# A fused embedding, attention and feed-forward kernel: the causal mask and the maximum of the second attention change engines, and its stages a new order

### What does this kernel compute?

```python
def _layernorm(x, axis=-1, eps=1e-05):
    m = jnp.mean(x, axis=axis, keepdims=True)
    v = jnp.var(x, axis=axis, keepdims=True)
    return (x - m) / jnp.sqrt(v + eps)

def _L1_attn_ref(x_q, w_q, w_k, w_v, w_o):      # 16 heads of 64
    q = jnp.einsum('ntc,hdc->nhtd', x_q, w_q)
    k = jnp.einsum('ntc,hdc->nhtd', x_q, w_k)
    v = jnp.einsum('ntc,hdc->nhtd', x_q, w_v)
    a = jnp.einsum('nhtd,nhsd->nhts', q, k) / math.sqrt(q.shape[3])
    t = a.shape[2]
    causal_forbidden = jnp.arange(t)[:, None] < jnp.arange(t)[None, :]
    a = jnp.where(causal_forbidden[None, None], -jnp.inf, a)
    a = jax.nn.softmax(a, axis=3)
    y = jnp.einsum('nhts,nhsd->nthd', a, v).reshape(a.shape[0], t, -1)
    return y @ w_o

h = h + _L0_attn_ref(_layernorm(h, axis=-1), ...)   # 16 heads of 16
h = h + _L0_ffn_ref(_layernorm(h, axis=-1), ...)    # experts
h = h + _L1_attn_ref(_layernorm(h, axis=-1), L1_attn_w_q, L1_attn_w_k, L1_attn_w_v, L1_attn_w_o)
h = h + _L1_ffn_ref(_layernorm(h, axis=-1), ...)    # quantized feed-forward
```

### What was edited?

In the second attention alone, the mask matmuls go. VectorE adds the mask to the scores as it moves them from psS to E, and then takes the maximum from E into one of four tiles instead of two. GpSimd subtracts the maximum in E in place. TensorE may write the next scores when the masked copy is done. The stages stand in a new order on every engine, and with them the uses of the banks. In every layer norm, the first attention's and the others' too, the row operation becomes a tensor_scalar with two scalars for each row in place of a scalar_tensor_tensor with one of them broadcast to a tensor, and it walks each row of 256 in crossed order: element 0, 128, 1, 129 and so on.

```diff
@@ -324,6 +324,11 @@
     eng.wait_ge(c["made"], 1)
 
 
+def crossed(rows):
+
+    return rows.rearrange("p (a b) -> p b a", a=2)
+
+
 class Norm:
 
 
@@ -359,8 +364,8 @@
     def rows(self, dve, q, dst, ready):
         dve.wait_ge(self.rstd_done, q.val(1, 1))
         for s in range(2):
-            dve.scalar_tensor_tensor(dst(s), rows_of(self.H, q, s), self.mv[0:S, s, 0:1],
-                                     self.rstd[0:S, s:s + 1].to_broadcast([S, D]), ALU.subtract, ALU.mult).then_inc(ready, 1)
+            dve.tensor_scalar(crossed(dst(s)), crossed(rows_of(self.H, q, s)), self.mv[0:S, s, 0:1],
+                              self.rstd[0:S, s:s + 1], ALU.subtract, ALU.mult).then_inc(ready, 1)
 
 
 def attention(nc, name, H, c, w, HD, sb, psum, sem, final=None, late=None, room=None, words=None):
@@ -391,7 +396,7 @@
         E = [sb(name + f"E{k}", [P, 8, S], F32) for k in range(DUOS)]
     else:
         E = [room[:, k * 8 * S:(k + 1) * 8 * S].rearrange("p (h k) -> p h k", h=8) for k in range(DUOS)]
-    rmax = [sb(name + f"rmax{k}", [P, 8], F32) for k in range(2)]
+    rmax = [sb(name + f"rmax{k}", [P, 8], F32) for k in range(2 if twin else DUOS)]
     rsum = [sb(name + f"rsum{k}", [P, 8], F32) for k in range(DUOS)]
     rinv = [sb(name + f"rinv{k}", [P, 8], F32) for k in range(DUOS)]
     pT = [sb(name + f"pT{k}", [P, 8, S], F32) for k in range(2)]
@@ -406,6 +411,7 @@
 
     xn_done = sem(name + "xn_done")
     scores_done, max_done, sub_done, exp_done = (sem(name + n) for n in ("scores_done", "max_done", "sub_done", "exp_done"))
+    masked_done = None if twin else sem(name + "masked_done")
     inv_done, scaled, turned, pT_done = (sem(name + n) for n in ("inv_done", "scaled", "turned", "pT_done"))
     filled = [sem(name + f"filled{k}") for k in range(NBANK)]
     copied = [sem(name + f"copied{k}") for k in range(NBANK)]
@@ -423,8 +429,9 @@
                  ("qk", 3), ("proj", 1)]
         BACK = [("oT", 0), ("oT", 1), ("oT", 2), ("oT", 3), ("proj", 0), ("proj", 1)]
     else:
-        ORDER = [("v", 0), ("v", 1), ("v", 2), ("oT", 1), ("v", 3), ("xT", 0), ("xT", 1), ("proj", 0), ("qk", 0), ("qk", 1), ("oT", 2),
-                 ("qk", 2), ("qk", 3), ("oT", 3), ("qk", 4), ("qk", 5), ("proj", 1), ("qk", 6), ("qk", 7), ("oT", 0)]
+        ORDER = [("v", 0), ("oT", 1), ("v", 1), ("v", 2), ("v", 3), ("xT", 0), ("proj", 0), ("xT", 1), ("oT", 2),
+                 ("qk", 0), ("qk", 1), ("qk", 2), ("oT", 3), ("qk", 3), ("qk", 4), ("qk", 5), ("qk", 6), ("proj", 1),
+                 ("qk", 7), ("oT", 0)]
         BACK = [("oT", 1), ("oT", 2), ("oT", 3), ("proj", 0), ("proj", 1)]
 
     def listed(*stages):
@@ -506,8 +513,8 @@
                 if d == 0:
                     wait_copied(pe, (before(p), ("qk", QK_USES - 1) if p.first or not twin else ("proj", 1)))
                 if not (p.first and d == 0):
-                    pe.wait_ge(sub_done, p.val(DUOS, d))
-                for e in range(2):
+                    pe.wait_ge(sub_done if twin else masked_done, p.val(DUOS, d))
+                for e in range(2 if twin else 0):
                     pe.matmul(psS[0:S, 4 * e:4 * e + 4, 0:S], identb[0:S, 0:S], mask[0:S], start=True, stop=False,
                               skip_group_check=True)
                 high, low = qkT[p.p0 % 2]
@@ -517,7 +524,8 @@
                         for e in range(2):
                             tile, row = head_place(i, 2 * (d % 2) + e)
                             m = pe.matmul(psS[0:S, 4 * e + i, 0:S], a[row:row + ROW, tile, s], b[row:row + ROW, QT + tile, s],
-                                          start=False, stop=(i == 3 and n == len(passes) - 1), skip_group_check=True)
+                                          start=(n == 0 and not twin),
+                                          stop=(n == len(passes) - 1 and (i == 3 or not twin)), skip_group_check=True)
                 m.then_inc(scores_done, 1)
 
             def turn(p, d, back=False):
@@ -628,32 +636,32 @@
 
             def slot64(p):
                 shared(p, "v", 0)
+                scores(p, 0)
+                shared(p, "oT", 1)
                 shared(p, "v", 1)
-                scores(p, 0)
+                turn(p, 2, back=True)
                 shared(p, "v", 2)
-                shared(p, "oT", 1)
                 shared(p, "v", 3)
                 scores(p, 1)
                 shared(p, "xT", 0)
-                turn(p, 2, back=True)
+                shared(p, "proj", 0)
                 shared(p, "xT", 1)
-                shared(p, "proj", 0)
+                shared(p, "oT", 2)
+                turn(p, 3, back=True)
+                scores(p, 2)
                 shared(p, "qk", 0)
                 shared(p, "qk", 1)
-                shared(p, "oT", 2)
-                turn(p, 3, back=True)
+                scores(p, 3)
                 shared(p, "qk", 2)
-                scores(p, 2)
+                turn(p, 0)
+                shared(p, "oT", 3)
                 shared(p, "qk", 3)
-                shared(p, "oT", 3)
                 shared(p, "qk", 4)
-                scores(p, 3)
                 shared(p, "qk", 5)
-                turn(p, 0)
+                shared(p, "qk", 6)
                 shared(p, "proj", 1)
+                shared(p, "qk", 7)
                 turn(p, 1)
-                shared(p, "qk", 6)
-                shared(p, "qk", 7)
                 shared(p, "oT", 0)
 
             slot = slot16 if twin else slot64
@@ -747,31 +755,31 @@
 
             def slot64(p):
                 copy_out(p, "v", 0)
+                copy_out(p, "oT", 1)
                 copy_out(p, "v", 1)
+                pT_copy(p, 2, back=True)
                 copy_out(p, "v", 2)
-                copy_out(p, "oT", 1)
+                copy_out(p, "v", 3)
                 exps(p, 0)
-                copy_out(p, "v", 3)
                 copy_out(p, "xT", 0)
-                pT_copy(p, 2, back=True)
                 copy_out(p, "xT", 1)
+                exps(p, 1)
+                copy_out(p, "oT", 2)
+                pT_copy(p, 3, back=True)
                 copy_out(p, "qk", 0)
                 copy_out(p, "qk", 1)
-                copy_out(p, "oT", 2)
-                pT_copy(p, 3, back=True)
-                exps(p, 1)
                 copy_out(p, "qk", 2)
                 copy_out(p, "oT", 3)
+                pT_copy(p, 0)
                 copy_out(p, "qk", 3)
-                exps(p, 2)
-                pT_copy(p, 0)
                 copy_out(p, "qk", 4)
                 copy_out(p, "qk", 5)
+                copy_out(p, "qk", 6)
+                exps(p, 2)
+                copy_out(p, "qk", 7)
+                pT_copy(p, 1)
+                copy_out(p, "oT", 0)
                 exps(p, 3)
-                copy_out(p, "qk", 6)
-                copy_out(p, "qk", 7)
-                copy_out(p, "oT", 0)
-                pT_copy(p, 1)
 
             slot = slot16 if twin else slot64
             run_slots(act, slot)
@@ -787,6 +795,13 @@
                 pool.tensor_tensor(E[d][0:S], E[d][0:S], rinv[d][0:S, :].unsqueeze(2).to_broadcast([S, 8, S]),
                                    ALU.mult).then_inc(scaled, 1)
 
+            def subtract(p, d):
+                if twin or ended(p):
+                    return
+                pool.wait_ge(max_done, p.val(DUOS, d + 1))
+                pool.tensor_tensor(E[d][0:S], E[d][0:S], rmax[d][0:S, :].unsqueeze(2).to_broadcast([S, 8, S]),
+                                   ALU.subtract).then_inc(sub_done, 1)
+
             def gather(p, n):
                 b = EARLY + 2 * p.p0 + n
                 if words and p.i is None and b < B:
@@ -802,13 +817,17 @@
             def slot(p):
                 if not (p.last or ended(p)):
                     norm.root(pool, p.shift(1))
+                subtract(p, 0)
                 scale_rows(p, 3, back=True)
+                subtract(p, 1)
                 scale_rows(p, 0)
                 gathered(p)
                 gather(p, 0)
                 if late and not ended(p):
                     split.low(pool, p, late["split"])
+                subtract(p, 2)
                 scale_rows(p, 1)
+                subtract(p, 3)
                 if final and not p.first:
                     final["norm"].root(pool, p.shift(-1))
                 scale_rows(p, 2)
@@ -822,8 +841,19 @@
             def largest(p, d):
                 if ended(p):
                     return
+                if twin:
+                    dve.wait_ge(scores_done, p.val(DUOS, d + 1))
+                    dve.tensor_reduce(rmax[d % 2][0:S, :], psS[0:S, :, 0:S], AX.X, ALU.max).then_inc(max_done, 1)
+                else:
+                    dve.wait_ge(masked_done, p.val(DUOS, d + 1))
+                    dve.tensor_reduce(rmax[d][0:S, :], E[d][0:S], AX.X, ALU.max).then_inc(max_done, 1)
+
+            def mask_scores(p, d):
+                if ended(p):
+                    return
                 dve.wait_ge(scores_done, p.val(DUOS, d + 1))
```

(31 more changed lines are left out.)

### Where does the old version spend its time?

The page is one execution under the profiler, slowest core; times in us unless marked ns, Lnnn a source line. Parts: engine busy times, 40 slices in busy tenths (PEclk is TensorE's granted clock), DMA queues, the critical chain, the costliest instruction groups (busy, mean ns, idle before and its releaser), DMA issues. The chain is left out here.

```text
span 1523.1 us, 40569 instructions
## 1 busy us (share of the span) xinstructions
PE 1393.5 (91%) x14490; PEld 1191.2 (78%) x14490; DVE 1048.6 (69%) x2357; ACT 991.0 (65%) x3470; POOL 474.1 (31%) x534
## 2 busy tenths in 40 slices
PE   6599999998689999999988999999999999856768
PEld 5488888886589999999987888888888888745545
DVE  2488888885677877777755677677677676545576
ACT  2399999997356454445455767677777677735554
POOL 4155555444212121212201232222222222335435
PEclk9799999998799999999998999999999999977765
DMA  8111111000100000000000000000000000000002
GB/s 228 41 38 35 36 36 36 28 28 1 75 15 8 14 14 7 14 7 14 7 2 1 2 1 0 0 0 0 0 0 0 0 0 0 2 1 0 0 28 71
DMA packets 17853, 29.93 MB, mean 20 GB/s; under 512 B 3816, under 2 KB 8648, under 8 KB 17672
## 3 DMA queue, kind: packets, MB, share of 16 engines
q1 hardware_dynamic: 16264, 26.72, 5.9%
q0 software_dynamic: 1536, 2.53, 0.6%
HBM read 24.27 MB, written 3.74 MB: 18 GB/s over the span
## 5 line engine op out<-in xcount | busy, mean ns | idle before, releaser
L1199 ACT ACTIVATE f_silu<-f_psD 128x228 f32<-128x228 f32 x256 | 92.3, 361 | 175.9 <-PE f_psD L277 174.6
L787 POOL TENSOR_TENSOR a_E<-a_E,a_rinv 114x912 f32<-114x912 f32 x64 | 109.4, 1710 | 285.3 <-DVE a_rinv L840 285.3
L826 DVE TENSOR_REDUCE a_rmax<-a_psS 114x8 f32<-114x912 f32 x128 | 141.5, 1106 | 74.2 <-PE a_psS L519 71.4
L714 ACT ACTIVATE a_E<-a_E,a_exp_scale 114x114 f32<-114x114 f32 x512 | 191.6, 383 | 0.7 <-DVE a_E L832 0.7
L860 DVE TENSOR_TENSOR a_qkT_low<-a_psM,a_qkT_high 128x456 f16<-128x456 f32 (+1 forms) x192 | 118.7, 625 | 62.8 <-ACT a_qkT_high L680 53.2
L1329 DVE TENSOR_TENSOR f_hid<-f_silu,f_psW 128x228 f32<-128x228 f32 x256 | 99.7, 389 | 85.0 <-ACT f_silu L1199 68.0
L787 POOL TENSOR_TENSOR f_x<-f_x,a_rinv 114x912 f32<-114x912 f32 x64 | 108.7, 1709 | 118.5 <-DVE a_rinv L840 118.5
L714 ACT ACTIVATE f_x<-f_x 114x114 f32<-114x114 f32 x512 | 144.1, 289 | 0.0
L275 PE MATMUL f_psU<-f_late_high,f_hid_high 128*114 128x256 bf16 x512 | 142.2, 278 | 1.0 <-DVE H L1349 0.2
L275 PE MATMUL a_psM<-a_xT_high,a_late_high 128*128 128x228 f16 x512 | 136.8, 267 | 3.6 <-DVE a_xT_low L860 3.6
L277 PE MATMUL f_psU<-f_late_high,f_hid_low 128*114 128x256 bf16 x512 | 139.8, 273 | 0.0
(11 more groups left out here) (255 smaller groups left out, 4305.6 us busy)
## 6 DMA issues: line engine op xcount, KB each, us to landing
a_next_piece<-f_late_dram SPq DMA_DIRECT2D x16, 256.0 KB, 2.7
a_after_piece<-a_late_dram SPq DMA_DIRECT2D x16, 256.0 KB, 2.9
f_next_piece<-a_late_dram SPq DMA_DIRECT2D x16, 256.0 KB, 2.6
out_dram<-H SPq DMA_DIRECT2D x32, 114.0 KB
f_x<-patches_dram SPq DMA_DIRECT2D x9, 384.0 KB, 10.5
H<-tok_rows SPq DMA_DIRECT2D x36, 32.0 KB, 4.0
raw_a_qk<-a_qk_dram SPq DMA_DIRECT2D x1, 1024.0 KB, 13.5
tok_W<-tok_W_dram SPq DMA_DIRECT2D x1, 768.0 KB, 4.5
```

The costliest lines, as they stand in the source:

```text
L714: m = act.activation(E[d][0:S, n, :], E[d][0:S, n, :], ACT.Exp, scale=scale, accum_out=rsum[d][0:S, n:n + 1])
L787: pool.tensor_tensor(E[d][0:S], E[d][0:S], rinv[d][0:S, :].unsqueeze(2).to_broadcast([S, 8, S]), ALU.mult).then_inc(scaled, 1)
L826: dve.tensor_reduce(rmax[d % 2][0:S, :], psS[0:S, :, 0:S], AX.X, ALU.max).then_inc(max_done, 1)
L1199: act.activation(act_s[j % 2][:].rearrange("p s k -> p (s k)"), psD[j % 2][:, 0:PAIR], ACT.Silu).then_inc(silu_done, 1)
```

### How long did it take before?

| | before |
|---|---|
| median of three runs | 1519.54 us (1519.28 to 1519.69) |
| profiled execution, its own time | 1526.43 us |
| its span | 1523.1 us |
| granted TensorE clock, mean | 0.937 |
| PE busy | 1393.5 us (91%) |
| DVE busy | 1048.6 us (69%) |
| ACT busy | 991.0 us (65%) |
| POOL busy | 474.1 us (31%) |

### What happened to the run time?

Slower: a run takes 3.3% more time than it did.

The changed kernel takes 1572.13 us (median of four, 1567.93 to 1575.88) against 1519.62 us for the kernel before: 1.033 times as long, 95% interval 1.0307 to 1.0352. The forecast was 1501 us, faster. The profiled span went from 1523.1 to 1566.8 us.

A forecast was written before the change was run, and what follows sets the result against it. The prediction took TensorE to set the pace in the second attention, 32.70 us a pair. A gain of 22 us, less 3 at the end and 1 for waits, left 18 us, or 1501 us, range 1492 to 1512.

The forecast's parts named there:

- What TensorE loses with the mask: Second attention, TensorE: dropping two mask matmuls per group of eight heads saves 0.35 us, 22 us over 64 groups (16 to 30).
- VectorE's new passes as dear as the old: Second attention, VectorE: the two new passes over each group take near the old 1105 and 1103 ns.
- GpSimd is no new limit: Second attention, GpSimd: four subtractions add 6.8 us to 8.5, 15.4 us of some 31 a pair, so no new limit.
- Off the path: VectorE's crossed row operation, reading one large tensor instead of two, takes about 0.5 us against 1017 ns, off the path.
- The end of the stage: End of the second attention: nothing covers the chain and ScalarE reaches the last exponentials later, losing some 3 us.
- The small waits in the loop: Loop of the second attention: an allowance of 1 us more in all for small waits.
- The way to the other side: Second attention: ScalarE copies value banks late, TensorE waits 2.5 us a pair for bank or scaled rows; 1541 us; slower 0.08.

### Why was the prediction wrong?

The change was to free TensorE of the mask and give GpSimd the subtraction. The forecast was 1501 us; the kernel took 1572.13 us against 1519.62.

**The main cause.** VectorE's row operation of the layer norm, 256 elements a partition, stands still while GpSimd runs a pass over the attention weights, and the change put two such passes (1.71 and 1.80 us) right behind the inverse root that releases it. The two row operations of a pair took 3.68 us instead of 1.97, TensorE waited 3.3 us for them in every pair but the first, and behind most of these waits it ran at 1.2 GHz for 3.4 or 6.8 us. With GpSimd's first subtraction held until the rows were written, and nothing else changed, the rows took 0.89 us, a pair 31.88 us instead of 36.03, and the kernel 1509.22 us, 0.9883 of the kernel before, measured beside it. This one overlap turned a gain of 1.2% into a loss of 3.3%.

**What TensorE loses with the mask: right.** The forecast took 0.35 us for each of 64 groups, 22 us. In the changed kernel the scores start 0.31 us behind the last matmul ahead of them (1059.72 to 1060.03), where a pass of that width takes 0.22 us; before it was 0.57 against 0.10. That is 0.38 us a group. By the time of a pair it is the same: with GpSimd's subtraction held until the rows were written a pair took 31.88 us; less the 0.66 us that TensorE still waits there (0.48 for the rows and 0.18 behind them) that is 31.2 us against 32.71 before, so 1.5 us a pair or 24 us.

**VectorE's new passes as dear as the old: right.** 1101 and 1100 ns, against 1105 and 1103.

**"GpSimd is no new limit": the step that failed.** The forecast added up GpSimd's busy time, 8.5 and 6.8 us of some 31. That sum was right (about 15 us a pair in the run with the held subtraction), and it answered the wrong question: what counted was when GpSimd runs. The trace of before held the sign: there the row operation took 1017 ns for one tile and 477 ns for the other, with the same size and form. The forecast blamed the form (two large tensors instead of one), expected 0.5 us from the new one and put it off the path. The timeline of before says otherwise. VectorE:

```profile
1011.70 1.97 DVE L362 SCALAR_TENSOR_TENSOR a_xn<-H,a_mv,a_rstd 114x256 f32<-114x256 f32 x2
```

GpSimd:

```profile
1011.27 1.71 POOL L787 TENSOR_TENSOR a_E<-a_E,a_rinv 114x912 f32<-114x912 f32 x1
```

GpSimd's pass ends at 1012.98, and the first of the two row operations (1.97 us less 0.48 for the second) at about 1013.2, just behind it. Over the trace the longest took 1570 ns, the median 480. The form did not matter for this: the old form in the changed kernel took 3.77 us a pair and the kernel 1583.68 us, the 11.6 us more being mostly low clock; the crossed form alone in the kernel before took 1.9 us a pair and the kernel 1522.57 us, 0.9982 of before (0.996 to 1.0005).

The Trainium skill, page "SBUF — State Buffer", section "Who interferes with whom", describes this: VectorE and GpSimd share one pair of ports, which whoever issues first holds for its whole instruction, while the other is fully blocked. On VectorE's side an instruction with two inputs in SBUF meets it when GpSimd's reads SBUF, and so does one in a mode that uses both ports, which a tensor_scalar can enter. The traces agree: the row operation was held in both forms, 3.68 us a pair as the crossed tensor_scalar and 3.77 us in the old form with two inputs, while the mask addition (one input in PSUM) and the maximum (one input) kept 1.1 us beside GpSimd's passes. They do not show which port was held, nor that the crossed form ran in such a mode: with nothing beside it, it was no faster than the old one (528 ns against 479).

**"Off the path": failed with it.** TensorE needs the rows of the next pair in this one, and in the new order it came to them at 1060.86 while VectorE could begin them only at 1060.41. There was room for about half a microsecond. With the old order, mask, maximum and subtraction divided as changed, the kernel took 1539.61 us, 1.0098 of before: fewer waits, since one of the two row operations got through ahead of GpSimd, but still a loss.

**Missing from the sum: the clock.** A gap of 3.3 us cost more than itself. Behind one of them the granted clock was 0.50 and 11 matmuls were spaced 0.21 us instead of 0.11, so 1.2 us more. The pairs of the changed kernel measure it whole: with a wait of 3.27 us and the clock at 1.00 throughout, one took 34.42 us; with the clock at 0.50 for about 3.4 us a pair took 35.8 to 36.1, and with about 6.8 us 37.33. So the low clock cost 1.4 to 1.7 us, or 2.9, on top of the wait, 1.6 us in the mean of 13 and 21 us in all. Of the 4.15 us between 36.03 and 31.88 it is 1.6; the other 2.5 are the longer wait. Even at the full clock the changed kernel would have lost: 34.42 us against 32.71 a pair.

**The end of the stage: hardly a loss.** The forecast charged 3 us for the drain. From the start of the last row operations of the loop to the end of the program, less the time of one pair, it was 217.0 us before, 216.1 after and 214.5 us with the held subtraction. The last pair, which lies in this stretch, saves about 1.5 us of masks too, so by this estimate the drain cost 0.6 us at most.

**The small waits in the loop: too low.** The forecast allowed 1 us for them in all. Once GpSimd was out of the way TensorE still waited 0.66 us in each pair, some 10 us over the stage. That this version, scaled to the 1519.62 us of the kernel before, comes to 1501.8 us, next to the forecast, is therefore partly luck: a term too high at the end and one too low in the loop.

**The way to the other side** was named as a wait of 2.5 us in every pair and 1541 us. TensorE did come to wait in every pair, but for the normalized rows and not for a bank or the scaled rows, and for 3.3 us with a slow clock behind it.

### What carries over to other kernels?

Before work goes to GpSimd, list what VectorE runs in the same microseconds and not only how busy GpSimd is: here a short SBUF-to-SBUF operation of VectorE, released by GpSimd and followed there by a long pass, took as long as that pass. If another engine waits for the short one, let GpSimd wait for it first; here one semaphore wait of 1.1 us on GpSimd was worth 4% of the kernel. When the same operation on the same size has two mean durations in a profile, lay the timelines of two engines side by side before a reason is given.

### What did the runs show of the hardware?

The crossed row operation, which walks each row of 256 as 0, 128, 1, 129 and so on, is slightly slower when nothing stands beside it: 528 ns median in the experts stage against 479 ns for the old form. It is held up by GpSimd all the same. When the rows started 0.16 us ahead of GpSimd's pass, GpSimd's pass took 1.84 us instead of 1.71: so VectorE's operation holds GpSimd's up as well, here by 0.13 us. And the low clock does not follow every gap: waits of 0.5 us (with the held subtraction) and of 1.0 and 1.1 us (with the old order) left the granted clock at 1.00 in every pair from 850 us on. In the changed kernel it also stayed at 1.00 behind the first wait of 3.3 us; behind the twelve later ones it was 0.50 for about 3.4 us (nine times) or 6.8 us (three times). What decides between these the runs do not show.
